# Block-sum columns read twelve at a time into VectorE's registers, and the sums moved behind a rank and a one-hot

## The edit

The register that holds a sum's column was loaded in `sum_step`, one value just before each sum. Now `read_cols` loads values ahead of the sums: in a loop's body the twelve of six steps at once, in its first step, and in peeled steps the two of the step. The read carries no bounds check at run time. In `edge_step` the first rank and the first one-hot of the next group come first, then the read, then the first sum, the second rank, the second sum, and the pick; before, the first sum opened the step and the one-hot came behind both sums.

```diff
+            cols = {}
+
+            def read_cols(i, c):
+                steps = 1
+                if not isinstance(i, int):
+                    steps = UNROLL if c == -1 else 0
+                if steps == 0 or not chunk_exists(i, c, 0):
+                    return
+                n = steps * CHUNKS_PER_GROUP
+                _, read = nc.values_load_multi_w_load_instructions(
+                    sum_col[0:1, ds(chunk_of(i, c, 0), n)], engines=[mybir.EngineType.DVE], min_val=0, max_val=ROWS - P,
+                    skip_runtime_bounds_check_because="the table holds multiples of 128 from zero to ROWS - P")
+                for k in range(n):
+                    cols[c + k // CHUNKS_PER_GROUP, k % CHUNKS_PER_GROUP] = read[k]
+
             def sum_step(i, c, r):
                 if not chunk_exists(i, c, r):
                     return
-                k = chunk_of(i, c, r)
-                col = dve.value_load(sum_col[0:1, ds(k, 1)], min_val=0, max_val=ROWS - P)
+                k, col = chunk_of(i, c, r), cols[c, r]
                 dve.wait_ge(chunk_mm, k + 1)
                 if needed(k):
                     dve.wait_ge(sum_done, k)
...
             def edge_step(i, c):
+                rank_step(i, c + 1, 0)
+                hot_step(i, c + 1, 0)
+                read_cols(i, c - 1)
                 sum_step(i, c - 1, 0)
-                rank_step(i, c + 1, 0)
+                rank_step(i, c + 1, 1)
+                sum_step(i, c - 1, 1)
                 pick_step(i, c + 2)
-                sum_step(i, c - 1, 1)
-                rank_step(i, c + 1, 1)
-                hot_step(i, c + 1, 0)
                 msg_step(i, c)
                 rank_step(i, c + 1, 2)
                 hot_step(i, c + 1, 1)
```

## The program it belongs to

```python
h = x @ W_in
Wij = ssp(f_ij[:, 0, :] @ W_f1 + b_f1) @ W_f2 + b_f2      # 20 radial features per edge
x_ij = h[idx_j] * Wij * f_ij_cutoff
agg = jax.ops.segment_sum(x_ij, idx_i, num_segments=n_atoms)
out = ssp(agg @ W_o1 + b_o1) @ W_o2 + b_o2
x = _layernorm(x + out)
```

## Where the time went without the edit

| | |
|---|---|
| median of 3 runs | 3046.58 us (3046.08 to 3050.85) |
| profiled execution's own time | 3046.2 us |
| its span | 3044.3 us |
| PE (TensorE matmul) busy | 2160.8 us, 71% |
| DVE (VectorE) busy | 2357.5 us, 77% |
| ACT (ScalarE) busy | 1445.1 us, 47% |
| POOL (GpSimd) busy | 1704.5 us, 56% |
| mean granted TensorE clock | 0.931 of full speed |
| DVE idle just before the block sums (line 1057, 716 of them) | 396.1 us, of it issue 308.2 us |
| one block sum, mean | 287 ns |
| one chunk one-hot (line 1040), mean | 746 ns |

### One profiled run, no edit

The page is one execution under the profiler, slowest core; times in us unless marked ns, Lnnn a source line. Parts: engine busy times, 40 slices in busy tenths (PEclk is TensorE's granted clock), DMA queues, the critical chain, the costliest instruction groups (busy, mean ns, idle before and its releaser), DMA issues.

```text
span 3044.3 us, 76032 instructions
## 1 busy us (share of the span) xinstructions
PE 2160.8 (71%) x15872; PEld 1742.7 (57%) x16068; DVE 2357.5 (77%) x8639; ACT 1445.1 (47%) x3604; POOL 1704.5 (56%) x1720
## 2 busy tenths in 40 slices
PE   5666666566765777677777777777777777778886
PEld 4544444445544565555556566655665665677775
DVE  6687777777776877777777788888888888777776
ACT  1456666666666444444444444545444444300344
POOL 3277777777777655555555556766666666600000
PEclk9788888988888999999999999999999999999998
DMA  5533333333332655555555555555555555477764
GB/s 166 181 94 97 98 96 99 95 95 100 97 97 89 181 144 147 145 142 158 141 147 146 145 154 157 167 162 158 160 161 159 157 159 161 137 209 212 196 187 133
DMA packets 237956, 436.01 MB, mean 143 GB/s; under 512 B 48843, under 2 KB 76435, under 8 KB 237667
## 3 DMA queue, kind: packets, MB, share of 16 engines
q1 hardware_dynamic: 179776, 309.51, 38.4%
q0 software_dynamic: 56256, 120.64, 11.0%
q10 hardware_dynamic: 1739, 4.09, 0.4%
HBM read 303.95 MB, written 130.09 MB: 143 GB/s over the span
## 4 chain that ended last, share of the span: by engine, by line
issue 31%; DVE 29%; POOL 13%; DVEq 12%; DMA 5%; PE 5%; SPq 3%; ACT 1%; POOLq 0%; ACTq 0%
POOL slots L485 13%; DVE rank_all L1019 8%; DVEq L1051 7%; DVE arena L996 6%; DVE next_slot L1022 4%; DMA slots<-arena,row_idx 3%; PE ps L666 2%; DVE arena L1040 2%; DVE agg_t L1057 2%; DVE arena L1008 2%; SPq L399 1%; SPq L407 1%; DVE pick_bits L987 1%; DMA arena<-slots 1%; DVEq L1057 1%
## 5 line engine op out<-in xcount | busy, mean ns | idle before, releaser
L485 POOL DMA_INDIRECT slots<-arena,row_idx x1664 | 1661.5, 998 | 938.7 <-DVE arena L1008 507.5
L666 PE MATMUL ps<-arena 128*128 128x128 f32 x5728 | 817.2, 291 | 222.4 <-DVE agg_t L1057 222.1
L666 PEld LDWEIGHTS ps<-arena 128*128 128x128 f32 x5728 | 723.0, 200 | 291.8 <-issue 146.7
L797 ACT ACTIVATE arena<-ps,cut_sb 128x128 f32<-128x128 f32 x1664 | 475.6, 368 | 683.3 <-PE ps L641 673.0
L653 PE MATMUL ps<-w_f_sb,arena 128*128 128x128 f32 x3328 | 467.7, 286 | 254.3 <-DVE arena L996 252.7
L651 PEld LDWEIGHTS ps<-bias,ones 128*128 128x128 bf16 x416 | 40.5, 97 | 891.7 <-DVE arena L996 766.2
L1019 DVE SCALAR_TENSOR_TENSOR rank_all<-ramp_sb,hi_f,next_slot 128x104 f32<-128x104 f32 x1664 | 534.4, 321 | 17.1 <-DVE row_idx L1031 11.6
L1022 DVE SCALAR_TENSOR_TENSOR next_slot<-ramp_sb,hi_f,next_slot 128x104 f32<-128x104 f32 x1664 | 541.0, 325 | 0.2
L1040 DVE SCALAR_TENSOR_TENSOR arena<-arena,block_low,ramp_sb 128x512 f32<-128x512 f32 x716 | 525.1, 746 | 18.7 <-DMA arena<-slots 18.0
L1057 DVE TENSOR_TENSOR agg_t<-agg_t,ps 128x128 f32 x716 | 205.6, 287 | 396.1 <-issue 308.2
L653 PEld LDWEIGHTS ps<-w_f_sb,arena 128*128 128x128 f32 x3328 | 468.0, 203 | 22.7 <-issue 9.8
(11 more groups left out here) (109 smaller groups left out, 1115.4 us busy)
## 6 DMA issues: line engine op xcount, KB each, us to landing
arena<-slots SPq DMA_DIRECT2D x716, 264.0 KB
dst_rep_bits<-dst SPq DMA_DIRECT2D x208, 256.0 KB
slots<-arena,row_idx POOLq DMA_INDIRECT x1664
h_win<-h_parts SPq DMA_DIRECT2D x208, 96.0 KB, 2.1
rbf_in<-rbf_t SPq DMA_DIRECT2D x208, 84.0 KB
h_parts<-agg_t SPq DMA_DIRECT2D x25, 384.0 KB, 3.2
x_in<-x_cols SPq DMA_DIRECT2D x25, 256.0 KB, 3.8
x_in<-x_rows SPq DMA_DIRECT2D x25, 256.0 KB, 3.6
```

Of the source, the lines that this page charges most:

```text
L485: nc.gpsimd.indirect_dma_start(out=slots, out_offset=bass.IndirectOffsetOnAxis(ap=row_idx[:, c % RING, q:q + 1].bitcast(u32), axis=0), in_ ...
L666: last = nc.tensor.matmul(ps_c[:, turn(c, r, 2), 0:P], chunk[:, turn(c, r, CHUNK_BUFS), t, 0:FEAT], one_hot[:, turn(c, r, ONE_HOTS), t, :] ...
L797: last = nc.scalar.activation(h_cut[:, c % 2, q, :], ps_h[:, c % 2, q * FEAT:(q + 1) * FEAT], ACT.Copy, scale=cut_sb[:, ds(group(i, c) * T ...
```

## A guess before measuring

VectorE was taken to set the pace: 6.3 us of gaps per six groups, less 0.6 us branch and 0.5 to 2 us read, saves 153 to 215 us over 248 groups. Predicted 2860 us, range 2795 to 2930.

## Measured

New time over old: 0.9056, so faster.

The kernel after takes 2758.78 us (2756.47 to 2761.21, 4 runs) against 3046.33 us beside it: a ratio of 0.9056 (95% interval 0.9040 to 0.9071), 287.5 us less.

The account below looks back on a forecast made before the run.

Parts of the forecast that it names:

- its gaps pass through to the period of a group: VectorE, busy 1013 of 1260 us, sets the pace; GpSimd and TensorE wait for it, so its idle time lengthens each group.
- the long waits before the block sums: Waits of up to 5.4 us in front of the block sums, which the forecast said the change leaves in place.
- the gaps, 1.05 us a group: VectorE's idle time before a group's two sums in the steady stretch: 0.61 us at the first, 0.43 us at the second.
- the 153 to 215 us forecast: Total saving forecast over the 248 groups that carry sums, from 3.7 to 5.2 us per six groups.
- the 10 us for the last stretch: After the last group, where sums wait on each other: a gain of at most some 10 us.
- 6.3 us of gaps in six groups: Idle time before the block sums, about 1.05 us a group, taken as removable before the remaining costs are subtracted.
- 0.6 us for the branch: Cost at a loop's end, said to stay after the change and subtracted from the gaps of each six groups.
- the read of twelve: The one read per six groups, expected to show 0.5 to 2 us behind the one-hot; an estimate without a profile row.
- 0.62 to 0.87 us a group: Forecast saving per group that carries sums, from 3.7 to 5.2 us saved per six groups.
- The 0.6 us of idle time: Gap before a group's first sum in the steady stretch, taken as the register read that the sequencer does in line.
- Putting the read behind a running one-hot: The one remaining read per six groups runs under a one-hot, so sums find inputs ready; 0.5 to 2 us still shows.
- The rival: Twelve values read one by one, nothing overlapped: six groups lose 9 us instead of 7, about 3110 us; slower given 0.06.

## Looking back

### Why the prediction was wrong

The main cause of the outcome, 287.5 us less of 3046 us, is that VectorE set the pace and its instruction stream lost idle time in front of the block sums, 396.1 us before and 45.0 us after; some 86 us of it came back in front of ranks and one-hots. It has three parts, each measured with kernels that add one step to the one before:

| step | time, us | ratio to the kernel before | worth, us |
|---|---|---|---|
| code moved by 96 instructions, nothing else | 2984.64 | 0.9782 | 68 |
| also the bounds check dropped from the single reads | 2827.02 | 0.9271 | 157 |
| reads of twelve without a check, in the old order (no instructions added) | 2763.20 | 0.9050 | 64 |
| the whole change | 2758.78 | 0.9056 | not told apart |

(The rows come from three comparisons; a worth is the difference of two times, which agrees with that of the ratios within 5 us.)

- That VectorE bounds the kernel where both streams run, and that its gaps pass through to the period of a group, was right. The period fell from 6.49 us in the third loop of edge groups to 5.52 us, and VectorE's busy share rose from 80% to 97%. GpSimd and TensorE had room at the new period (881 and 1030 us busy of 1200).
- The step that failed is the remark in the forecast's sum that the long waits before the block sums, of up to 5.4 us, stay. The estimate took the gaps, 1.05 us a group, from a stretch at 2000 us, in the third edge loop. The mean over 1200 to 2460 us was 1.30 us, and the difference was put down to waits that the change doesn't touch. In fact VectorE stood 3.47 us after the branch of the second loop, at each of the 19 branches back of its 20 trips, against 0.23 us in the third: 19 times 3.24 us is 62 us. With the code moved by 96 one-element memsets, and the loop as long as before, the stand was gone and the kernel took 68 us less. The change shortens the code, the loop from 311 recorded instructions a trip to 263, and took the stand away by the way; whether by the shorter loop or by its new place no run took apart. The diff doesn't show this, but the profile before did: 84 instruction packets from 1100 to 1800 us and none from 2300 to 2600 us, and a longest wait of 5.4 us in one loop and 1.2 us in the other, both with the same body.
- On this bears the Trainium skill, page "Runtime: NRT & Kernel Launch", section "Instruction fetch mechanics": most engines hold two blocks of 256 instructions, and a taken branch to a target outside of them has to wait until it is fetched. An estimate from that page's figures is that a loop of 311 instructions touches two blocks or three, as its start falls. The traces agree in that at 311 instructions the place decides (3.47 us or 0.23 us); the size of the blocks no run here shows.
- The rest of the sum was nearly of the right size and a little low. Without the 68 us the change brought about 220 us, at the upper end of the 153 to 215 us forecast and the 10 us for the last stretch. One cause is arithmetic: from 6.3 us of gaps in six groups the sum took off 0.6 us for the branch, which those gaps did not hold, as the branch's 0.6 us came on top of them at a loop's end. Over 248 groups that is 25 us. The other is the read of twelve, put at 0.5 to 2 us in the open behind the one-hot: it showed 0.38 us in a trip of the loop, with a load of about 0.85 us. The period fell by 0.97 us a group and not by 0.62 to 0.87 us; in the third loop VectorE's idle time fell by 0.87 us a group (1.07 to 0.20) and its busy time by 0.10 us (5.42 to 5.32).
- The last stretch, with a gain of some 10 us forecast, got slower: from the last group's activation to the end it took 396 us before and 404 us after. With the reads of twelve in the old order it took 388 us, so what the reads gave there the order took back; with single reads the order alone took it from 396 to 409 us. Why was not tested.
- The mechanism was told too simply. The 0.6 us of idle time was called the register read; the load was 0.30 us of it, and behind it came 0.19 us of register operations and an assertion of the bounds check. Dropping the check alone, with a load before every sum and the old order, brought 157 us: more than twice what going from two loads a group to one in six groups brought after it (64 us). The prediction didn't price the check, though the diff drops it.
- Putting the read behind a running one-hot was counted on as a part of the gain. With single reads the new order is worth 79 us (2984.64 to 2905.96 us, both with the code moved). With reads of twelve it brought nothing that can be measured in the kernel's time, 0.9050 without it and 0.9056 with it: five steps of six then have nothing to hide, and the 0.04 us a group that it still gave in the loops, some 10 us, went in the slower last stretch.
- The rival, that twelve values would be read one after the other at 0.6 to 0.9 us each (3110 us), fell: twelve in one load took 0.85 to 0.98 us in the loops. Its time did not follow from its own figures either: 2 us more for each six groups is 83 us over 248 groups, so 3129 us.

### What to carry to other kernels

Before pricing an instruction's wait from one stretch, compare the same wait in every loop of the same body: where one copy of a loop has a much longer longest wait behind its branch, look for instruction packets in the DMA view and price them apart, since a change in the code's length or place can take them away, as it did here. A value read into a register in front of an instruction costs its whole chain in the queue, load, check and address; list the queue's own instructions of that line, drop the check where the table's range is known, and read several values at once. Moving work in front of a wait and removing the wait are substitutes, so their gains don't add.

### What the runs showed of the hardware

- A loop of 311 recorded VectorE instructions stood 3.47 us after each branch back in one place of the code, with about five instruction packets of 8 KB a trip, and 0.23 us in three others (the third loop of the same program, and the second one moved by 60 and by 96 instructions). With the new order alone the loop in the first place, of 309 instructions, stood 3.53 us.
- A register load of one value took 0.30 us, one of two mostly 0.52 to 0.55 us, one of twelve 0.85 to 0.98 us in the loops. A bounds check added 0.19 us of register operations and 0.02 us of assertion; from the load to the sum it was 0.80 us with the check and 0.54 us without it.
